# Dense experts with x scaled by gate rows on GpSimd ahead of the key product, and all 32 value products summed in one PSUM bank

## What was changed

VectorE no longer multiplies and accumulates. Instead, at the start of a group's experts, PE transposes the gates of the 512 tokens into bank 7, ScalarE copies them to SBUF and stores them to DRAM as 32 rows of 512. The SyncE queue reads each row back, broadcast to 128 partitions, into one of four buffers (`spread`); GpSimd multiplies the buffer with the transposed tokens; PE's key product takes the scaled tokens. The value products of all 32 experts are summed in bank 7, and VectorE adds the bank to `acc` once. PE's experts now wait for the finished gates, and the experts begin six turns (`HOLD`) later and take their extra turns after every third expert instead of every second. The programs of SyncE and GpSimd, which were plain sequences, are now also written in turns. In the last group the hidden products alternate between banks 6 and 0 as before.

```diff
 RING = 4
+SPREAD = 4
+HOLD = 6
...
-        MOE_BANKS = (6,), (7,)
-        LAST_BANKS = (6, 0), (7, 1)
+        MOE_BANKS = (6,)
+        LAST_BANKS = (6, 0)
+        SUM_BANK = 7
...
-        def pe_moe(pe, g, hidden, output):
+        def pe_moe(pe, g, hidden):
 
             n = len(hidden)
 
-            pe.wait_ge(F1("sexp"), g * 2 + 2)
+            pe.wait_ge(F1("gate_ready"), g * 2 + 2)
+            pe.wait_ge(F1("sum_done"), g + 1)
+            for t in range(GT):
+                last = nc.tensor.transpose(PS[0:E1, SUM_BANK, t * P:(t + 1) * P], gate[:, t, :], ident)
+            last.then_inc(F1("gateT_mm"), 1)
+            for _ in range(HOLD):
+                yield
             for e in range(E1 + 1):
                 if e < E1:
+                    if not e:
+                        pe.wait_ge(F1("gateT_ready"), g + 1)
+                    pe.wait_ge(F1("scaled"), g * E1 + (e + 1))
 
                     pe.wait_ge(F1("he_ready"), g * E1 + (e + 3 - n))
-                    mm(bank(hidden[e % n]), keys[:, e, :], xT2[:], start=True, stop=True).then_inc(F1("he_mm"), 1)
+                    mm(bank(hidden[e % n]), keys[:, e, :], spread[:, e % SPREAD, :], start=True, stop=True).then_inc(F1("he_mm"), 1)
                 if e:
                     pe.wait_ge(F1("he_ready"), g * E1 + (e + 2))
-
-                    pe.wait_ge(F1("acc_done"), g * E1 + (e + 2 - n))
                     for t in range(GT):
-                        last = mm(PS[:, output[(e - 1) % n], t * D:(t + 1) * D], he[:, (e - 1) % 2, t * P:(t + 1) * P],
-                                  values[:, e - 1, :], start=True, stop=True)
+                        last = mm(PS[:, SUM_BANK, t * D:(t + 1) * D], he[:, (e - 1) % 2, t * P:(t + 1) * P],
+                                  values[:, e - 1, :], start=(e == 1 and t == 0), stop=(e == E1 and t == GT - 1))
                     last.then_inc(F1("ye_mm"), 1)
                 yield
-                if e % 2:
+                if e % 3 == 1:
                     yield
...
-                alternate(lambda s: pe_second(pe, g + 1, s), pe_moe(pe, g, *MOE_BANKS))
-            run_all(pe_moe(pe, GROUPS - 1, *LAST_BANKS))
+                alternate(lambda s: pe_second(pe, g + 1, s), pe_moe(pe, g, MOE_BANKS))
+            run_all(pe_moe(pe, GROUPS - 1, LAST_BANKS))
...
         def act_moe(a, g, hidden):
             n = len(hidden)
+
+            a.wait_ge(F1("gateT_mm"), g + 1)
+            act(gateT, PS[0:E1, SUM_BANK, :], ACT.Copy).then_inc(F1("gateT_ready"), 1)
+            a.wait_ge(F1("gateT_ready"), g + 1)
+            a.dma_start(gate_rows, gateT).then_inc(F1("gate_out"), 16)
+            for _ in range(HOLD):
+                yield
             for e in range(E1 + 1):
                 if e < E1:
                     a.wait_ge(F1("he_mm"), g * E1 + (e + 1))
@@ -729,7 +749,7 @@
                     a.wait_ge(F1("ye_mm"), g * E1 + (e + 1))
                     act(he[:, e % 2, :], bank(hidden[e % n]), ACT.Relu).then_inc(F1("he_ready"), 1)
                 yield
-                if e % 2:
+                if e % 3 == 1:
...
-        def dve_moe(d, ch, g, output):
-            n = len(output)
-
-            d.wait_ge(F1("gate_ready"), g * 2 + 2)
+        def dve_moe(d, ch, g):
+
+            for _ in range(HOLD):
+                yield
             for e in range(E1 + 1):
-                if e:
-                    d.wait_ge(F1("ye_mm"), g * E1 + (e + 2))
-
-                    d.wait_ge(F1("acc_done"), g * E1 + (e + 1))
-                    for t in range(GT):
-                        last = V.scalar_tensor_tensor(acc[:, t, :], PS[:, output[(e - 1) % n], t * D:(t + 1) * D],
-                                                      gate[:, t, e - 1:e], acc[:, t, :], ALU.mult, ALU.add)
-                    last.then_inc(F1("acc_done"), 1)
                 yield
-                if e % 2:
+                if e % 3 == 1:
                     yield
-            need_apart(d, F1("acc_done"), g * E1 + (E1 + 2))
+            d.wait_ge(F1("ye_mm"), g * E1 + (E1 + 2))
+            V.tensor_tensor(acc[:], PS[:, SUM_BANK, :].rearrange("p (t d) -> p t d", t=GT), acc[:], ALU.add).then_inc(F1("sum_done"), 1)
+            need_apart(d, F1("sum_done"), g + 2)
             run_all(*[dve_ln(ch, sem("fin_ready"), s, acc, acc) for s in range(STREAMS)])
...
             made_v = made_rows.rearrange("(p n) d -> p n d", p=P)
             sp.wait_ge(sem("returned"), 16 * PAIRS)
-            for g in range(GROUPS):
-
-                sp.wait_ge(sem("y_used"), 2 * g + 2)
-                for s in range(STREAMS):
-                    mine_k = slice(ST * s * TOP0, ST * (s + 1) * TOP0)
-                    sp.dma_start(yrows[:, mine_k, :], made_v[:, (g * GT + ST * s) * TOP0:(g * GT + ST * (s + 1)) * TOP0, :])\
-                      .then_inc(sem(f"y_in{s}"), 16)
-                sp.wait_ge(R1("v_ready"), g * 8 + 4 * GROUPS)
-                context(g)
-                if not g:
+            def sp_moe(g):
+
+                sp.wait_ge(F1("gate_out"), 16 * (g + 1))
+                for _ in range(HOLD - 3):
+                    yield
+                for e in range(E1 + 1):
+                    if e < E1:
+                        if g * E1 + e >= SPREAD:
+                            sp.wait_ge(F1("he_mm"), g * E1 + e + 1 - SPREAD)
+                        sp.dma_start(spread[:, e % SPREAD, :], gate_rows[e].partition_broadcast(P))\
+                          .then_inc(sem(f"spread_in{e % SPREAD}"), 16)
+                    yield
+                    if e % 3 == 1:
+                        yield
+
+            def sp_second(g, s):
+                if not s:
+                    sp.wait_ge(sem("y_used"), 2 * g + 2)
+                own_k = slice(ST * s * TOP0, ST * (s + 1) * TOP0)
+                sp.dma_start(yrows[:, own_k, :], made_v[:, (g * GT + ST * s) * TOP0:(g * GT + ST * (s + 1)) * TOP0, :])\
+                  .then_inc(sem(f"y_in{s}"), 16)
+                if s:
+                    sp.wait_ge(R1("v_ready"), g * 8 + 4 * GROUPS)
+                    context(g)
+                for _ in range(2):
+                    yield
+                if s and not g:
                     sp.wait_ge(sem("y_used"), 4)
                     sp.dma_start(keys, io["keys"]).then_inc(sem("kv_in"), 16)
                     sp.dma_start(values, io["values"]).then_inc(sem("kv_in"), 16)
-
+                for _ in range(18):
+                    yield
                 for t in range(ST):
-                    for s in range(STREAMS):
-                        i = ST * s + t
-                        tile(sp, sem("bd_ev_a"), g, t, s, per=2)
-                        tile(sp, sem("bd_ev_v"), g, t, s, per=2)
-                        sp.dma_start(relbuf[i], bds[s].rearrange("p r h -> p (r h)")).then_inc(sem(f"bd_out{s}"), 16)
-                    for s in range(STREAMS):
-                        i = ST * s + t
-                        sp.wait_ge(sem(f"bd_out{s}"), g * 32 + 16 * (t + 1))
-                        for j in range(2):
-                            shifted = bass.AP(relbuf_t, i * P * REL * H + j * SEQ * REL * H + (SEQ - 1) * H,
-                                              [[REL * H - H, SEQ], [1, SEQ * H]])
-                            sp.dma_start(skew[64 * j:64 * j + 64, i, :, :].rearrange("p j h -> p (j h)"), shifted)\
-                              .then_inc(sem(f"bd_in{i}"), 16)
+                    i = ST * s + t
+                    tile(sp, sem("bd_ev_a"), g, t, s, per=2)
+                    tile(sp, sem("bd_ev_v"), g, t, s, per=2)
+                    sp.dma_start(relbuf[i], bds[s].rearrange("p r h -> p (r h)")).then_inc(sem(f"bd_out{s}"), 16)
+                    yield "step"
+                    sp.wait_ge(sem(f"bd_out{s}"), g * 32 + 16 * (t + 1))
+                    for j in range(2):
+                        shifted = bass.AP(relbuf_t, i * P * REL * H + j * SEQ * REL * H + (SEQ - 1) * H,
+                                          [[REL * H - H, SEQ], [1, SEQ * H]])
+                        sp.dma_start(skew[64 * j:64 * j + 64, i, :, :].rearrange("p j h -> p (j h)"), shifted)\
+                          .then_inc(sem(f"bd_in{i}"), 16)
+                    yield
+                for _ in range(7):
+                    yield
+
+            for g in range(GROUPS):
+                alternate(lambda s: sp_second(g, s), sp_moe(g - 1) if g else None)
+            run_all(sp_moe(GROUPS - 1))
...
-            n = GROUPS * LN_FIRST
+            asked = [GROUPS * LN_FIRST]
+
+            def answer():
+                norm(asked[0])
+                asked[0] += 1
+
+            def pool_second(s):
+                for turn in range(30):
+                    if turn in (0, 5, 15, 27):
+                        for _ in range(2 if turn == 15 else 1):
+                            yield "step"
+                            answer()
+                    if turn < 29:
+                        yield
+
+            def pool_moe(g):
```

(38 more changed lines are left out.)

## What the kernel has to compute

```python
def _forward(src, ..., sel_w, keys, values):
    ...
    src = src + attn_out
    x2 = _layernorm(src, ln2_g, ln2_b)
    sel = jax.nn.sigmoid(x2 @ sel_w)                       # 32 experts
    scores, idx = jax.lax.top_k(sel, K)                    # K = 4
    gate = (jax.nn.one_hot(idx, E, dtype=sel.dtype) * scores[..., None]).sum(-2)
    h = jax.nn.relu(jnp.einsum('bsd,edh->bseh', x2, keys))
    moe_out = jnp.einsum('bseh,ehd,bse->bsd', h, values, gate)
    return src + moe_out
...
x = _layernorm(x + _L1_ffn_ref(x, ...), axis=-1)
```

## Where the time went without the edit

| | |
|---|---|
| Time, median of three runs | 1090.92 us (1089.62 to 1094.18) |
| Profiled execution | 1089.28 us, span 1087.5 us |
| PE busy (products) | 809.4 us, 74% |
| DVE (VectorE) busy | 622.6 us, 57% |
| ACT (ScalarE) busy | 373.3 us, 34% |
| POOL (GpSimd) busy | 169.0 us, 16% |
| Chain that ended last, by engine | PE 53%, DVE 26%, issue 8%, ACT 5%, POOL 4%, DMA 3% |
| Mean granted clock of TensorE | 0.874 of full speed |

### One profiled run, no edit

One profiled execution on the slowest core, in us unless ns is written; L12 is line 12 of the kernel. 1 busy time (PEld: TensorE's weight loads), 2 busy tenths in 40 slices (PEclk: granted clock), 3 DMA queues, 4 the chain that ended last, 5 costly groups with the idle time before them and its releaser, 6 DMA issues.

```text
span 1087.5 us, 16710 instructions
## 1 busy us (share of the span) xinstructions
PE 809.4 (74%) x5848; PEld 535.5 (49%) x5892; DVE 622.6 (57%) x1896; ACT 373.3 (34%) x722; POOL 169.0 (16%) x196
## 2 busy tenths in 40 slices
PE   4877787877477476785786985679687678697897
PEld 3554554545166244253554554456435455444575
DVE  5565555655022355646566586656577657568566
ACT  2524333252024052521253632244442126353232
POOL 0027063260736201001001001000101000100100
PEclk9999999999789698966898995699897589899699
DMA  9401010000374500530000260000081000032000
GB/s 332 170 23 30 0 39 1 20 1 0 107 230 115 203 31 2 207 102 0 1 2 1 97 212 11 1 0 2 1 268 50 2 1 1 1 138 94 10 1 11
DMA packets 43167, 68.50 MB, mean 63 GB/s; under 512 B 24348, under 2 KB 33306, under 8 KB 41947
## 3 DMA queue, kind: packets, MB, share of 16 engines
q1 hardware_dynamic: 35355, 65.79, 18.5%
q0 software_dynamic: 5632, 0.77, 0.5%
q10 hardware_dynamic: 2112, 1.05, 0.3%
HBM read 39.56 MB, written 39.26 MB: 72 GB/s over the span
## 4 chain that ended last, share of the span: by engine, by line
PE 53%; DVE 26%; issue 8%; ACT 5%; POOL 4%; DMA 3%; DVEq 0%; SPq 0%; POOLq 0%; ACTq 0%
PE PS L550 10%; PE PS L544 9%; PE PS L527 7%; DVE mx L930 4%; DVE work L931 4%; PE PS L425 3%; DVE acc L1063 3%; PE PS L410 3%; DVE work L928 3%; PE PS L419 2%; PE PS L390 2%; POOL rstd L1241 2%; PE PS L319 2%; PE PS L370 2%; ACT work L669 2%
## 5 line engine op out<-in xcount | busy, mean ns | idle before, releaser
L1063 DVE SCALAR_TENSOR_TENSOR acc<-PS,gate,acc 128x128 f32<-128x128 f32 x512 | 143.9, 343 | 130.1 <-PE PS L550 130.0
L550 PEld LDWEIGHTS PS<-late,land 128*128 128x128 f32 x1024 | 144.4, 207 | 105.1 <-issue 104.2
L527 PE MATMUL PS<-warm_b,ones_b 128*128 128x512 bf16 x476 | 152.0, 419 | 27.7 <-DMA yrows<-made_rows 17.5
L550 PE MATMUL PS<-late,land 128*128 128x128 f32 x1024 | 147.8, 291 | 30.2 <-DVE acc L1063 30.2
L544 PE MATMUL PS<-xT,late 128*128 128x512 f32 x256 | 153.3, 685 | 18.8 <-ACT land L730 13.6
L1241 POOL TENSOR_TENSOR rstd<-ve,half 128x2 f32<-128x2 f32 x64 | 43.8, 701 | 794.7 <-DVE ve L832 794.7
L730 ACT ACTIVATE land<-PS 128x512 f32<-128x512 f32 x128 | 77.0, 602 | 127.9 <-PE PS L544 127.8
L1248 POOL DMA_INDIRECT taken_rows<-tab,dest x96 | 93.8, 978 | 91.8 <-DVE dest L1003 64.1
L669 ACT ACTIVATE work<-work 128x1024 f32<-128x1024 f32 x48 | 51.0, 1064 | 143.3 <-DVE work L931 143.3
L419 PE MATMUL PS<-cst,work 128*128 128x128 f32 x384 | 55.8, 292 | 38.7 <-ACT work L669 38.7
L625 ACT ACTIVATE xT<-PS 128x256 f32<-128x256 f32 x48 | 18.5, 385 | 192.0 <-PE PS L319 192.0
(11 more groups left out here) (176 smaller groups left out, 1086.6 us busy)
## 6 DMA issues: line engine op xcount, KB each, us to landing
relbuf<-big SPq DMA_DIRECT2D x16, 1016.0 KB, 4.6
work<-in_w SPq DMA_DIRECT2D x24, 352.0 KB, 5.0
big<-relbuf SPq DMA_DIRECT2D x32, 256.0 KB, 4.1
made_rows<-yrows SPq DMA_DIRECT2D x4, 1536.0 KB, 16.1
yrows<-made_rows SPq DMA_DIRECT2D x8, 768.0 KB, 7.1
ctx<-in_ctxT SPq DMA_DIRECT2D x16, 256.0 KB
late<-taken_rows SPq DMA_DIRECT2D x8, 402.0 KB, 6.9
taken_rows<-yrows SPq DMA_DIRECT2D x2, 1536.0 KB, 7.6
```

Source lines behind the costliest of these rows:

```text
L527: mm(bank(bk), ones_b[:], warm_b[:], start=True, stop=True)
L550: last = mm(PS[:, output[(e - 1) % n], t * D:(t + 1) * D], he[:, (e - 1) % 2, t * P:(t + 1) * P], values[:, e - 1, :], start=True, stop=True)
L1063: last = V.scalar_tensor_tensor(acc[:, t, :], PS[:, output[(e - 1) % n], t * D:(t + 1) * D], gate[:, t, e - 1:e], acc[:, t, :], ALU.mult, ...
```

## Measured

The edit cost 5.1% of the run time.

The changed kernel takes 1145.41 us (1139.5 to 1151.57, four runs) against 1090.27 us before (1086.61 to 1094.18, four runs): ratio 1.051, 95% interval 1.044 to 1.057. It is 55 us slower. The profiled execution after is the slowest of its four, so that the two profiled spans are 62 us apart.

What follows compares the result with a forecast made beforehand. In the stages no engine is full and the chain alternates between PE and VectorE, which waits for value products. From 1090.9 us, less 21 us in the stages, plus 9 us in the tail: about 1079 us, range 1046 to 1106.

Steps and rivals of the forecast that it cites:

- VectorE's relief gains 12 us a stage: Three late stages: most of 10 us accumulation and a small part of 48 us expert products gained, 36 us in three.
- Layer norms wait behind a multiplication, 5 us a stage: Three stages: half of about ten norms each wait a microsecond for GpSimd, 15 us in all, cutting the gain to 21 us.
- The tail loses about 9 us: Last group's experts alone: about 10 us late start, 1 us returned by one accumulation less, PE at 1.76 us per expert.
- The rival named: Tail: multiplication or read-back takes 2.3 us per expert, 17 us more, stages give nothing, near 1110 us; slower given 0.24.

## Looking back

### Why the prediction was wrong

**The outcome and its causes.** The kernel went from 1090 to 1145 us. The change gained what it was made for and lost more around it. Most of it lies in three stages, the late stretches in which the dense experts of one group run beside the attention of the next; the last group's experts run alone in the tail. The ring is the reading back of gate rows into four buffers; a kernel "with no ring" leaves out the reading back and the multiplication. The places are the turns in which an expert's steps stand among those of the attention. `yrows` are the results of the sparse experts, which VectorE sums up at the start of a stage. In profiled executions the three stages took 518.1 us before and 567.2 us after, the tail 66.2 and 77.3 us. Four parts account for the stages:

| part | three stages | whole kernel, medians | shown by |
|---|---|---|---|
| VectorE no longer accumulates each expert | -30.8 us | -33 us | no ring and the old places: 1057.4 us |
| experts start six turns later, at closer spacing | +27.9 us | +34 us | no ring and the new places: 1091.5 us |
| GpSimd's 128x512 multiplications | +35.0 us | +33 us | 2 of 512 columns multiplied: 1112.9 us |
| second stream's load of `yrows` behind the wait for the stored gates | +16.9 us | +19 us | both loads ahead of it: 1126.1 us |

In the stages they add up to 49.0 of the 49.1 us lost, and the tail lost another 11.1. The first two rows of the medians are less sure. With no ring and the old places the ratio to the kernel before was 0.974 (0.966 to 0.983), a gain of 18 to 37 us, and its profiled execution was over 6 us faster than the others in a stretch ahead of the stages that the change does not touch, at a granted clock of 0.88 against 0.82. The stages alone are free of that stretch. They come from one execution of each kernel, though.

The main cause is the cost of what had to be put around the sum in one bank: multiplications that hold up VectorE, worth more than the whole gain, then later places for the experts, worth nearly as much as the gain, and the moved load.

**"VectorE's relief gains 12 us a stage": right.** Without ring and at the old places the three stages took 487.3 us against 518.1, which is 10.3 us a stage. At the new places they took 515.2 us without ring, against 551.5 us in the kernel before with only the places changed, which is 12.1 us a stage. The prediction made its 12 us of most of the 10 us of accumulation on the chain and a small part of the expert products there; how the measured gain splits was not shown.

**"Layer norms wait behind a multiplication, 5 us a stage": this step failed, in its mechanism and its size.** The sum had 15 us for it, and the multiplications cost 35.0 us in the stages. The powers of GpSimd were not late in a way that mattered: in the three stages VectorE's idle time ahead of its subtraction of the mean (`x<-x,mv,rstd`) for GpSimd's power is 5.9 us both before and after. What happens is that GpSimd, having answered a norm, at once runs the multiplications that had queued up behind that wait (1.27 us each, up to four in a row), just when VectorE runs the norm's own instructions. A subtraction of the mean beside a multiplication then takes 1.25 to 1.30 us in place of 0.34, and a product with the norm's gain 1.48 to 1.50 us in place of 0.42. Over the stages 18 subtractions and 6 products were held in this way, 23.3 us in all. With 2 of 512 columns multiplied all are back at their old durations, and the stages are 35.0 us shorter. Of these, PE waited 23.0 us less for norm results and 4.1 us less for the multiplication itself, and was busy for 7.2 us less (382.7 in place of 389.9); why it was busy for less is not shown. The Trainium skill, page "SBUF — State Buffer", section "Who interferes with whom", states that a VectorE instruction in a 2-port mode contends with GpSimd and that the second of the two is blocked for the whole of the first, that one with two SBUF inputs contends with a GpSimd instruction that reads SBUF, and that one with at most one SBUF input and no 2-port mode does not contend. The trace agrees: the float32 subtraction of the mean and the product with two SBUF inputs are held each time that they overlap a multiplication by more than 0.05 us, while `work<-PS,mx` of the attention, which reads PSUM and one SBUF tile, overlapped one eight times and was never longer than 1225 ns.

```profile
L951 DVE TENSOR_TENSOR work<-PS,mx x32: 1223/1224/1225, 38.2 to 959.7; 128x1024 f32<-128x1024 f32 x32
```

**The places of the experts were not priced.** This term stood at nothing in the sum, and it measured 27.9 us in the stages, the largest omission. In the first 14 to 17 us of a stage VectorE sums rows and computes the first norm, and PE has little but experts. Before, five instructions of key products (two and a half experts) and value products stood there in the third stage; after, none. With no ring this stretch lasts 13.8 or 13.9 us with 2.4 or with 8.3 us of PE work in it, so experts are free there. With the new places four experts more fell into the cross attention and relative positions of the third stage, and these became 14.1 us longer and the self attention 7.2 us shorter, for a PE busy time that in the whole stage was lower (125.5 against 130.7 us). That is 3.5 us for each expert where PE needs 1.75 for it alone: in these two parts PE was busy for 6.3 us more, and it waited 7.7 us more for VectorE and ScalarE. Why it waits more there was not settled, nor was the later start told apart from the closer spacing.

**The order of the SyncE queue was not priced either.** This term too stood at nothing, and it measured 16.9 us in the stages. The load of the second stream's rows had been issued early, ahead of the stage. In the new program it stands behind a wait for the stored gates, which are ready only when the stage begins, and VectorE waits 4.4 to 4.9 us for it in each stage. The load alone moved ahead takes 19 us off the kernel. It takes away the 13.8 us of waiting and 4.5 us in which subtractions of the mean were held. The last amount may be counted in the multiplications' 35.0 us too, since a kernel with both repairs was not run.

**"The tail loses about 9 us": right in kind, 11.1 us measured.** The first key product is 11.3 us behind the gates' exponential, against 0.3 us before, so it is 11 us late where 10 were forecast. Afterwards the ring keeps up with PE at 1.75 us per expert, as forecast. Without the ring the tail is 71.1 us against 66.2 before, so 5 us of it are due to waiting for the gates and to their transposition, and the other 6 us come with ring and multiplication.

**The rival named.** The way to be slower that the prediction gave, a ring that takes 2.3 us per expert in the tail, did not happen. Its price of 1110 us also left out the 9 us of late start that the prediction's own sum had, with which it comes to 1117 us. The kernel ended slower in the stages, by two terms that the sum lacked and one that it had at well under half. A rival theory on the result was that the relative positions of the third stage were slow since the ring shared one queue with `relbuf`, the transfers of that part. It also failed: with the ring's transfers on the SyncE queue but almost no multiplication this part took 78.5 us, where the kernel with no ring took 78.2. With the ring on ScalarE's queue it took 83.6 us against 81.2, but there 128 issues of 0.33 us were added to ScalarE's work.

### What to carry to other kernels

Work moved to GpSimd can cost VectorE time even when both programs have room, if a multiplication that reads SBUF runs at the same moment as an instruction of VectorE such as these norms have. A GpSimd program that waits in order for a VectorE result and has work queued behind the wait makes that moment come often, right at VectorE's next instructions. Price every stretch from which filler work is taken away or into which it is put, by how long the stretch lasts with and without it: the same change of places cost 33 us of stages where VectorE accumulated and 28 us where it did not. And when one queue is given a new wait, look at which old transfers now stand behind it.

### What the runs showed of the hardware

- A GpSimd multiplication of 128x512 float32 takes 1267 ns in the median, one of 128x2 195 ns, while the power of -0.5 on 128x2 takes 701 ns. VectorE's addition of 128x512 with one input in PSUM takes 680 ns, so GpSimd needs 1.9 times as long. The Trainium skill, page "GPSIMD Engine Reference", section "Elementwise — side-by-side cycle accounting", gives 1.96 for a float32 addition of 2048 elements on both. This trace is near it, though it sets a multiplication against an addition, at 512 elements.
- VectorE's norm instructions beside such multiplications took up to 1298 and 1497 ns in place of 343 and 418, so one instruction is held for about 0.9 to 1.1 us. With multiplications of 195 ns none of them was longer than 420 ns.
- Reading one row of 2 KB back to 128 partitions (256 KB) landed in 3.2 us in the median (3.0 to 6.2). The 32 such transfers of the third stage, with their waits and with multiplications of two columns, made its cross attention 0.7 us and its relative positions 0.3 us longer (60.4 and 78.5 us against 59.7 and 78.2 with none).
